# Twelve-stage decoder on eight cores: the linear attention of the second last stage gets its heads' result turned in 32 x 32 blocks, and every engine a new order list

## The chip, the cores and the metric

One Trainium2 chip, 8 cores. Each core computes 4 of the 32 batch entries, without any exchange between cores. The metric is the device time of the slowest core in microseconds (us).

## The reference

Four layers, each of a self attention, a cross attention and a feed-forward block with a residual and a layer norm behind it: 12 blocks in a row on x of 128 tokens by 128 features a batch entry, all in f32. The change is in block 11, the cross attention of layer 3, a small transformer with two linear attentions over 8 heads of 16 features:

```python
def _mhla(xq, xk, xv, Wq, Wk, Wv, Wo, masked):
    Q = jnp.einsum('bsq,hqd->bhsd', xq, Wq)
    K = jnp.einsum('bsq,hqd->bhsd', xk, Wk)
    V = jnp.einsum('bsq,hqd->bhsd', xv, Wv)
    ...
    A = jnp.einsum('bhsd,bhse->bhde', jax.nn.softmax(K / SCALE, axis=-1), V)
    Bm = jnp.einsum('bhsd,bhde->bhse', jax.nn.softmax(Q / SCALE, axis=-1), A)
    b, h, w, dd = Bm.shape
    Bm = Bm.reshape(b, w, h * dd)
    return Bm @ Wo.T
y = y + _mhla(y, y, y, Wq1, Wk1, Wv1, Wo1, masked=True)
y = _ln(y, g1, b1)
y = y + _mhla(y, mem, mem, Wq2, Wk2, Wv2, Wo2, masked=False)
y = _ln(y, g2, b2)
h = y @ E1.T @ D1.T
...
```

What matters is `Bm.reshape(b, w, h * dd)`. It isn't preceded by a transpose of heads and tokens. So row t' of the reshaped matrix, in place of token t' with its 8 heads, holds 8 neighbouring tokens of one head: row h * 16 + a holds tokens 8a to 8a + 7 of head h, each with 16 features. The product with Wo then sums over (token within the eight) and feature.

## The kernel before

Each core keeps its four batch entries t = 0 to 3 in SBUF and runs 12 stages: l0a, l0x, l0f, l1a, l1x, l1f, l2a, l2x, l2f, l3a, l3x, l3f. A stage is written as one generator for each engine and lane, cut into steps by `yield`. What follows what on an engine isn't decided by a scheduler at run time: the table `ORDER` (from L129) holds for each of TensorE, ScalarE, GpSimd and VectorE one list of words such as `l3x0` or `l2f1*2`, and `Core.run` takes one step of that generator for each word. Engines work through their lists in order and wait on semaphores at the head of a step, so a step that waits holds up everything behind it in that engine's list. Where two stages touch, the lists interleave them. SyncE loads the weights of a stage when the stage two before it is done (`sync_program`).

The change is in stage l3x, `factor_transformer`. It has four lanes, one for each batch entry, and each lane passes the class `FactorHeads` twice: m1 (self, masked) and m2 (over 77 context rows padded to 96). So there are eight passes. In a pass the engines do this, in order:

1. TensorE projects q, k and v (`pe_project`, L1913); VectorE takes maxima and subtracts them (`dve_low`, L1966 to L1977), ScalarE copies v and takes the exponentials, VectorE sums, inverts and scales k and q (`dve_normalize`, L1987 to L1991).
2. TensorE multiplies k by v (`pe_factor`, L1920) and transposes q (`pe_turn`, L1924). VectorE masks the product to its 8 diagonal blocks of 16 x 16 (`dve_factor`, L1995), ScalarE copies the transposed q (`act_turned`, L1953).
3. TensorE multiplies the two (`pe_heads`, L1930): partition = (head, feature), column = token. ScalarE copies this to `bT` (`act_heads`, L1957).
4. `spread_heads` (L1999) writes `lt`, 128 partitions x 1024 columns: for each of 8 token offsets r, the columns (head, a) hold `bT` of token 8a + r where the partition belongs to that head, and zero elsewhere. It runs on GpSimd for lanes 0 and 2, on VectorE for lanes 1 and 3 (`SPREAD_ON`).
5. TensorE sums over r 8 matmuls of 128 x 128 with the weight `l3x_wo`, which is laid out 8 times over the partitions (`pe_output`, L1936).
6. VectorE adds the residual (`add`, L2138) and takes the moments (L1570 to L1577), GpSimd the power -1/2 (L1593), VectorE scales (`scale`, L1582 and L1588), TensorE transposes (L2086), ScalarE copies (L2120), and the next pass or the small feed-forward block follows (L2091 to L2100).

In f32 each matmul shows as two records of the trace. The four lanes share 8 PSUM banks of 512 f32 columns: two banks for each lane, cut into quarters by `area(t, k)`, of which the first two of each bank are used.

Of the kernel before, what the change touches and what calls it, by code (L numbers as in the profile page):

```python
# [69 lines left out]
class Core:  # L70
# [41 lines left out]
    def run(self, engine, eng):  # L112
# [18 lines left out]
        l0a0*2 l0a1*2 l0x0 l0a0 l0a1 l0a0*2 l0x0 l0a1 l0x0 l0a0 l0a1 l0x1 l0x0*2 l0a1 l0x0 l0x1 l0x0 l0x1*3  # L131
        l0x0*3 l0x1*2 l0x0*3 l0x1 l0x0*2 l0x1 l0x0 l0x1*2 l0x0*3 l0x1 l0x0 l0x1*4 l0x0 l0x1 l0x0 l0x1 l0x0
        l0x1*2 l0x0*3 l0x1 l0x0*3 l0x1*3 l0x0 l0x1*6 l0f0*5 l0f1*3 ternary*2 l0f0 l0f1*2 ternary l0f0 ternary
        l0f1*2 l0f0*2 l0f1 l0x1 l0f1 l0f0*2 ternary l0f0 l0f1 l0x0 ternary*2 l0f1 ternary*2 l1a0 l0f1 l0f0
        l1a0*2 l1a1 l1a0 l1a1 l1a0 l1a1 l1a0*2 l1a1 l1a0*3 l1a1 l1a0*2 l1a1 l1a0 l1a1 l1a0*2 l1a1*2 l1a0 l1a1
        l0f1 l1a0 l1a1 l1a0 l1a1*5 l1a0*2 l1a1 l1a0*2 l1a1*4 l1a0 l1a1 l1a0 l1a1*2 l1x0*3 l1x1 l1x0 l1x1*3
        l1x0 l1x1 l1x0 l1a1 l1x0*4 l1x1*2 l1a0 l1x1 l1x0*2 l1x1*2 l1x0*4 l1x1 l1x0 l1x1*5 l1x0*2 l1x1 l1x0*2
        l1f0 l1x0 l1f0 l1x1*3 l1x0 l1x1*2 l1x0*2 l1f1*2 l1f0 l1x1 l1f0 l1x1 l1f1 l1f0 l1f1 l1f2*2 l2a0 l1f3*2
# [2427 lines left out]
```

## Time and profile before

| what | value |
|---|---|
| time, median of 3 runs | 547.68 us (521.49, 547.68, 576.79) |
| the profiled execution | 522.89 us, of which the span of the slowest core is 521.1 us |
| spans of the eight cores | 514.9 to 521.1 us |
| TensorE busy | 430.8 us, 83% |
| VectorE busy | 376.1 us, 72% |
| ScalarE busy | 193.3 us, 37% |
| GpSimd busy | 115.4 us, 22% |
| from HBM | 19.75 MB |

PE is TensorE's matmuls, PEld its weight loads, DVE VectorE, ACT ScalarE, POOL GpSimd. The page cuts the span into 40 slices of 13 us and gives the busy share of each in tenths:

```profile
PE   4369978999999999996459799799999997678742
DVE  4899888757557564788984798374665566996897
POOL 6044111010054402022544222000000012222211
PEclk9999999999999999989665899899999999996855
```

Stage l3x fills slices 34 to 39 of them. There TensorE isn't full, VectorE is at six to nine tenths, and GpSimd is at work.

### The profile page before, as it was taken

Reading aid. Unit: us, or ns where it says so; the run is one execution under the profiler, and the core shown is the slowest. Engines: PE = TensorE matmul, PEld = TensorE weight load, DVE = VectorE, ACT = ScalarE, POOL = GpSimd, SP = SyncE. Lnnn points to the kernel's source line nnn. Section 1 sums busy time; section 2 is a strip of 40 time slices with the busy share of each in tenths; the row PEclk is TensorE's granted clock in tenths of the full one; section 3 lists DMA queues with packets and bytes.
Section 4 is the critical chain, followed back from the end, with each engine's and each line's share of the span. In section 5 each row is a group of like instructions: output and inputs, shape, how many; then the busy total and the mean of one; then the engine's idle time right before and its main releaser. Section 6 shows DMA issues by size and latency. Waiting matters only on the chain.

```text
span 521.1 us, 8454 instructions; the slowest of 8 cores (514.9 to 521.1 us)
## 1 busy us (share of the span) xinstructions
PE 430.8 (83%) x3000; PEld 360.0 (69%) x3000; DVE 376.1 (72%) x1140; ACT 193.3 (37%) x440; POOL 115.4 (22%) x139
## 2 busy tenths in 40 slices
PE   4369978999999999996459799799999997678742
PEld 2137776778989889895247587688888986657402
DVE  4899888757557564788984798374665566996897
ACT  2215346354655454562232354542212214221331
POOL 6044111010054402022544222000000012222211
PEclk9999999999999999989665899899999999996855
DMA  7600040000030000200430004204000040000000
GB/s 194 205 0 1 1 92 1 0 3 1 1 137 26 3 0 1 77 1 1 135 100 1 2 0 141 103 1 163 1 2 0 19 137 2 1 1 0 2 0 21
DMA packets 10128, 20.55 MB, mean 39 GB/s; under 512 B 2502, under 2 KB 6278, under 8 KB 9574
## 3 DMA queue, kind: packets, MB, share of 16 engines
q1 hardware_dynamic: 10086, 20.01, 12.4%
q8 instruction: 24, 0.39, 0.3%
q14 instruction: 18, 0.15, 0.1%
HBM read 19.75 MB, written 0.26 MB: 38 GB/s over the span
## 4 chain that ended last, share of the span: by engine, by line
PE 57%; DVE 16%; issue 12%; DMA 5%; ACT 4%; POOL 2%; SPq 2%; PEld 1%; POOLq 1%; PEldq 1%; DVEq 1%; ACTq 0%
PE bank L1175 8%; PE bank L1104 4%; PE bank L1114 4%; PE bank L1124 4%; PE bank L1193 4%; PE bank L1145 3%; PE bank L1163 3%; DMA l2f_w_l2f_w<-in_l2f_w 2%; PE bank L599 2%; PE bank L862 2%; DMA w_l1a_out<-in_l1a_out 2%; PE bank L850 2%; PE bank L628 2%; PE bank L851 2%; PE bank L1936 2%
## 5 line engine op out<-in xcount | busy, mean ns | idle before, releaser
L944 DVE TENSOR_TENSOR l2f_h<-l2f_sg,bank 128x256 f32<-128x256 f32 x32 | 12.9, 419 | 17.4 <-ACT l2f_sg L895 17.2
L1936 PE MATMUL bank<-l3x_w_l3x_wo,l3x_lt 128*128 128x128 f32 x128 | 19.3, 314 | 3.2 <-POOL l3x_lt L1999 3.0
L895 ACT ACTIVATE l2f_sg<-bank 128x256 f32<-128x256 f32 x32 | 11.6, 383 | 26.3 <-PE bank L851 26.2
L1936 PEld LDWEIGHTS bank<-l3x_w_l3x_wo,l3x_lt 128*128 128x128 f32 x128 | 18.3, 227 | 3.8 <-POOL l3x_lt L1999 3.4
L850 PE MATMUL bank<-l2f_xT,l2f_w_l2f_w 128*128 128x256 f32 x64 | 20.2, 399 | 0.0
L862 PEld LDWEIGHTS bank<-l2f_w_l2f_w,l2f_h 128*128 128x128 f32 x128 | 17.6, 191 | 2.9 <-issue 1.1
L851 PE MATMUL bank<-l2f_xT,l2f_w_l2f_w 128*128 128x256 f32 x64 | 19.5, 388 | 0.0
L862 PE MATMUL bank<-l2f_w_l2f_w,l2f_h 128*128 128x128 f32 x128 | 18.6, 278 | 0.6 <-issue 0.3
L1347 DVE TENSOR_TENSOR l3a_w<-bank,w_const 128x512 f32<-128x512 f32 x16 | 10.2, 685 | 10.1 <-PE bank L1145 9.8
L628 PE MATMUL bank<-l0x_eT,l0x_v 96*128 96x128 f32 x128 | 16.2, 275 | 0.0
L628 PE MATMUL bank<-l2x_eT,l2x_v 96*128 96x128 f32 x128 | 16.1, 275 | 0.0
L1261 ACT ACTIVATE l1a_e<-l1a_e 128x512 f32<-128x512 f32 x16 | 9.9, 629 | 16.1 <-DVE l1a_e L1343 16.1
L628 PEld LDWEIGHTS bank<-l0x_eT,l0x_v 96*128 96x128 f32 x128 | 15.3, 192 | 0.0
L628 PEld LDWEIGHTS bank<-l2x_eT,l2x_v 96*128 96x128 f32 x128 | 15.2, 192 | 0.0
L1175 PEld LDWEIGHTS bank<-l1a_v,l1a_w 128*128 128x128 f32 x128 | 14.7, 192 | 0.5 <-issue 0.5
L1175 PE MATMUL bank<-l3a_v,l3a_w 128*128 128x65 f32 x128 | 14.9, 275 | 0.1
L1593 POOL TENSOR_TENSOR l3a_n_rstd<-l3a_n_ve,w_const 128x1 f32<-128x1 f32 x4 | 2.2, 562 | 57.1 <-DVE l3a_n_ve L1577 57.1
L1593 POOL TENSOR_TENSOR l1x_n_rstd<-l1x_n_ve,w_const 128x1 f32<-128x1 f32 x8 | 4.9, 618 | 44.9 <-DVE l1x_n_ve L1577 44.9
L1175 PE MATMUL bank<-l1x_v,l1x_w 96*128 96x65 f32 x128 | 14.9, 274 | 0.0
L1175 PEld LDWEIGHTS bank<-l3a_v,l3a_w 128*128 128x128 f32 x128 | 14.6, 192 | 0.3 <-issue 0.3
L1175 PE MATMUL bank<-l1a_v,l1a_w 128*128 128x65 f32 x128 | 14.8, 274 | 0.0
L1323 DVE COPY l1x_v<-bank 77x512 f32<-77x512 f32 x8 | 5.5, 687 | 12.8 <-PE bank L1124 12.8
(529 smaller groups left out, 1301.8 us busy)
## 6 DMA issues: line engine op xcount, KB each, us to landing
l2x_fb<-in_fside SPq DMA_DIRECT2D x4, 616.0 KB, 7.8
l2f_w_l2f_w<-in_l2f_w SPq DMA_DIRECT2D x1, 2048.0 KB, 10.2
w_l1a_qkv<-in_l1a_qkv SPq DMA_DIRECT2D x1, 1536.0 KB, 9.0
l1x_w_l1x_wkv<-in_l1x_wkv SPq DMA_DIRECT2D x1, 1024.0 KB, 5.3
l2f_w_l2f_w<-in_l2f_w SPq DMA_DIRECT2D x1, 1024.0 KB, 12.2
l3x_w_l3x_wo<-in_l3x_wo SPq DMA_DIRECT2D x2, 512.0 KB, 4.3
l1f_w_l1f_wide<-in_l1f_wide SPq DMA_DIRECT2D x1, 960.0 KB, 4.7
w_l1a_out<-in_l1a_out SPq DMA_DIRECT2D x1, 512.0 KB, 11.4
```

The source lines that it names most:

```text
L628: last = pe.matmul(bank[p][PV][:, 0:T], v[:, p, h * D:(h + 1) * D], eT[:, p, h, :], start=(h == 0), stop=(h == HEADS - 1))
L850: pe.matmul(pg(c, p)[0:m, :], wg, res.xT[:, p, :], start=True, stop=True)
L851: pe.matmul(pu(c, p)[0:m, :], wu, res.xT[:, p, :], start=True, stop=True).then_inc(hidden_done[p], 1)
L862: last = pe.matmul(ybank(y, p)[:, b * D:(b + 1) * D], h[:, p, c % buffers, b * T:(b + 1) * T], w, start=(k == 0 and b == 0), stop=(k == le ...
L1104: last = pe.matmul(bank[p][Q[half]][:, (c % 4) * T:(c % 4 + 1) * T], wq[:, c * 128:(c + 1) * 128], xT[:, p, :], start=True, stop=True)
L1114: last = pe.matmul(bank[p][KB[half]][:, (c % 4) * K:(c % 4 + 1) * K], wk[:, c * 128:(c + 1) * 128], src, start=True, stop=True)
L1124: pe.matmul(bank[p][V[half]][0:K, :], src, wv[:, half * 512:(half + 1) * 512], start=True, stop=True).then_inc(v_done, 1)
L1145: last[a] = pe.matmul(bank[p][2 * half + a][:, at * K:(at + 1) * K], whole[rows, p, f, :], padded[rows, p, f, :], start=(at == 0), stop=(k ...
L1163: last = pe.transpose(bank[p][EB[c]][0:K, j * T:(j + 1) * T], e[:, p, 4 * c + j, :], core.ident)
L1175: last = pe.matmul(bank[p][OB[c]][:, (h - h0) * (HD + 1):(h - h0 + 1) * (HD + 1)], w[:, p, place[h], :], v[:, p, h, :], start=True, stop=True)
L1193: last = pe.matmul(bank[p][Y][:, 0:D], oT[:, c, :], wo[:, c, :], start=(c == 0), stop=(c == 7 and not bias_row))
L1936: last = pe.matmul(self.area(t, 0), self.lt[:, t, r * T:(r + 1) * T], self.wo[:, r, :], start=(r == 0), stop=(r == self.R - 1))
```

## The change

Between the product of step 3 and the sum over heads of step 5, the change puts another layout:

- `am`, the masked factor, is written with each head's 16 columns in a block of 32 (`am[:, t, :, 0:16]`), and `qT` with the tokens regrouped as (r, a), each group of 16 in a block of 32. The other 16 columns are zero, from two new memsets of 128 x 1024 on GpSimd (L2040, L2041) in front of the one that was there.
- `pe_heads` now has qT as the stationary and am as the moving operand, and runs twice, for token offsets r 0 to 3 and 4 to 7: partition = (r, a), column = (head, feature), 256 columns each. It writes the halves of the two banks that were free (`wide`).
- `dve_turn_blocks` (L1996) transposes each of the two results in blocks of 32 x 32 on VectorE, straight from PSUM to `rows`, so that the partition becomes (r, feature) and the column (head, a).
- `pe_output` sums 2 matmuls in place of 8. `l3x_wo` is laid out in 2 x 128 columns in place of 8 x 128: 128 KB in place of 512 KB for each of the two.
- `act_heads`, `spread_heads`, `SPREAD_ON`, `bT`, `lt` and the constant `mask_h16` are gone.
- ScalarE's first step of a lane waits for the memsets too (`padded`).
- All four lists of `ORDER` are new, for all 12 stages, not for l3x alone.

```diff
     def pe_heads(self, pe, t):
...
-        pe.matmul(self.area(t, 3), self.am[:, t, :], self.qT[:, t, :], start=True, stop=True).then_inc(self.b_done, 1)
+        for u in range(2):
+            last = pe.matmul(self.wide(t, u), self.qT[:, t, 4 * u:4 * u + 4, :].rearrange("p r a -> p (r a)"),
+                             self.am[:, t, :, :].rearrange("p h d -> p (h d)"), start=True, stop=True)
+        last.then_inc(self.b_done, 1)
 
     def pe_output(self, pe, t):
-        engine = SPREAD_ON[t]
-        pe.wait_ge(self.spread[engine], SPREAD_ON[:t + 1].count(engine))
-        for r in range(self.R):
-            last = pe.matmul(self.area(t, 0), self.lt[:, t, r * T:(r + 1) * T], self.wo[:, r, :],
-                             start=(r == 0), stop=(r == self.R - 1))
+        pe.wait_ge(self.rows_ready, t + 1)
+        for u in range(2):
+            last = pe.matmul(self.area(t, 0), self.rows[:, t, u, 0, :], self.wo[:, u, :],
+                             start=(u == 0), stop=(u == 1))
         last.then_inc(self.y_done, 1)
...
-        act.activation(self.qT[:, t, :], self.area(t, 0), ACT.Copy).then_inc(self.qT_ready, 1)
-
-    def act_heads(self, act, t):
-        act.wait_ge(self.b_done, t + 1)
-        act.activation(self.bT[:, t, :], self.area(t, 3), ACT.Copy).then_inc(self.bT_ready, 1)
+        act.activation(self.qT[:, t, :, 0:T // self.R], self.area(t, 0).rearrange("p (a r) -> p r a", r=self.R),
+                       ACT.Copy).then_inc(self.qT_ready, 1)
...
-        dve.tensor_tensor(self.am[:, t, :], self.area(t, 2), self.core.mask_blk16, ALU.mult).then_inc(self.a_ready, 1)
-
-    def spread_heads(self, eng, t):
-        eng.wait_ge(self.bT_ready, t + 1)
-        eng.tensor_tensor(
-            self.lt[:, t, :].rearrange("p (r h a) -> p r h a", r=self.R, h=self.H),
...
+        dve.tensor_tensor(self.am[:, t, :, 0:self.E], self.by_head(self.area(t, 2)), self.by_head(self.core.mask_blk16),
+                          ALU.mult).then_inc(self.a_ready, 1)
+
+    def dve_turn_blocks(self, dve, t):
+        dve.wait_ge(self.b_done, t + 1)
+        for u in range(2):
+            last = dve.transpose(self.rows[:, t, u, :, :].rearrange("p x (h a) -> p h x a", h=self.H), self.wide(t, u))
+        last.then_inc(self.rows_ready, 1)
...
+            pool.memset(am[:, :, :, :], 0.0)
+            pool.memset(qT[:, :, :, :], 0.0)
             pool.memset(zT[:, :, :], 0.0).then_inc(padded, 1)
...
     "tensor": """
-        l0a0*2 l0a1*2 l0x0 l0a0 l0a1 l0a0*2 l0x0 l0a1 l0x0 l0a0 l0a1 l0x1 l0x0*2 l0a1 l0x0 l0x1 l0x0 l0x1*3
+        l0a0*2 l0x0 l0a1*2 l0x1 l0a0 l0a1 l0a0*2 l0a1 l0x0 l0x1 l0x0 l0a1 l0x0*2 l0x1 l0x0 l0x1 l0x0 l0x1
```

How the change moves instructions shows at three places. The first is VectorE's queue where lanes 0 and 1 end the heads of their first pass. `l3a_r` to `l3a_n_ve` is the layer norm of stage l3a for the last batch entry. Before:

```order
L1991 TENSOR_TENSOR l3x_q<-l3x_q,l3x_tot 128x128
L1368 TENSOR_TENSOR l3a_r<-l3a_y,w_x 128x128
L1570 BN_STATS l3a_n_bn<-l3a_r 128x6
L1574 BN_AGGR l3a_n_mv<-l3a_n_bn 128x2
L1577 TENSOR_SCALAR l3a_n_ve<-l3a_n_mv 128x1
L1995 TENSOR_TENSOR l3x_am<-bank,w_const 128x128
L1599 TENSOR_SCALAR w_x<-l3a_r,l3a_n_mv,l3a_n_rstd 128x128
L1995 TENSOR_TENSOR l3x_am<-bank,w_const 128x128
L1999 TENSOR_TENSOR l3x_lt<-l3x_bT,w_const 128x1024
L1966 TENSOR_REDUCE l3x_top<-bank 128x8
```

The same place of the change:

```order
L1986 TENSOR_TENSOR l3x_q<-l3x_q,l3x_tot 128x128
L1990 TENSOR_TENSOR l3x_am<-bank,w_const 128x8x16 x2
L1368 TENSOR_TENSOR l3a_r<-l3a_y,w_x 128x128
L1570 BN_STATS l3a_n_bn<-l3a_r 128x6
L1574 BN_AGGR l3a_n_mv<-l3a_n_bn 128x2
L1577 TENSOR_SCALAR l3a_n_ve<-l3a_n_mv 128x1
L1996 STREAM_TRANSPOSE l3x_rows<-bank 128x8x2x16 x2
L1599 TENSOR_SCALAR w_x<-l3a_r,l3a_n_mv,l3a_n_rstd 128x128
L1996 STREAM_TRANSPOSE l3x_rows<-bank 128x8x2x16 x2
L2129 TENSOR_TENSOR l3x_s<-bank,w_x 128x128
```

Both masked factors now stand ahead of the layer norm of l3a. One spread of 1024 columns on VectorE has become two pairs of transposes, since lane 0, whose spread was GpSimd's, is turned on VectorE too.

The second is TensorE's queue at the same place, from lane 1's first factor on. Before:

```order
L1920 MATMUL bank<-l3x_v,l3x_k 128x128
L1924 MATMUL bank<-w_ident,l3x_q 128x128
L2071 MATMUL bank<-w_ident,w_x 128x128 x2
L1930 MATMUL bank<-l3x_qT,l3x_am 128x128
L1913 MATMUL bank<-l3x_w_l3x_wq_284,l3x_xT 128x128
L1913 MATMUL bank<-l3x_w_l3x_wk_285,l3x_xT 128x128
L1913 MATMUL bank<-l3x_w_l3x_wv_286,l3x_xT 128x128
L1936 MATMUL bank<-l3x_w_l3x_wo_287,l3x_lt 128x128 x8
```

The same place of the change:

```order
L1916 MATMUL bank<-l3x_v,l3x_k 128x128
L1920 MATMUL bank<-w_ident,l3x_q 128x128
L1927 MATMUL bank<-l3x_am,l3x_qT 128x256 x4
L1934 MATMUL bank<-l3x_w_l3x_wo_287,l3x_rows 128x128 x2
L2063 MATMUL bank<-w_ident,w_x 128x128 x2
L1934 MATMUL bank<-l3x_w_l3x_wo_287,l3x_rows 128x128 x2
L1909 MATMUL bank<-l3x_w_l3x_wq_284,l3x_xT 128x128
```

The four products of 256 columns belong to lanes 0 and 1. The output sums of both lanes now stand ahead of the projections of lanes 2 and 3, and have 2 matmuls in place of 8.

The third is the start of the kernel on TensorE, where stage l0a computes its two lanes and l0x multiplies its first keys (L586, which needs the context and all weights of l0x). Before:

```order
L383 MATMUL bank<-l0a_w_l_wv,l0a_xT 128x128 x2
L2324 MATMUL bank<-bias_parts,pick 128x256
L315 MATMUL bank<-w_ident,w_x 128x128 x2
L379 MATMUL bank<-l0a_xT,l0a_w_l_wq 128x256
L380 MATMUL bank<-l0a_xT,l0a_w_l_wk 128x256
```

The same place of the change:

```order
L383 MATMUL bank<-l0a_w_l_wv,l0a_xT 128x128 x2
L2314 MATMUL bank<-bias_parts,pick 128x256
L586 MATMUL bank<-w_cT,l0x_w_l0x_wk 128x77
L315 MATMUL bank<-w_ident,w_x 128x128 x2
L379 MATMUL bank<-l0a_xT,l0a_w_l_wq 128x256
```

The first keys of l0x now stand ahead of the second lane of l0a.

## Rows read from the trace of the kernel before

**Rows 1.** Busy time of each engine in three stretches: ahead of l3x, l3x, l3f.
```profile
core 0: us, PE busy (x) PEld busy (x) DVE busy (x) ACT busy (x) POOL busy (x), PEclk, DMA share, GB/s
0.00:431.58 431.58, 374.43 (x2673) 318.04 (x2673) 303.23 (x873) 167.77 (x359) 93.76 (x114) 0.95 0.15 47
431.58:501.70 70.12, 49.38 (x292) 38.48 (x290) 56.95 (x212) 20.66 (x72) 19.31 (x21) 0.83 0.00 1
501.70:521.10 19.40, 7.03 (x39) 3.48 (x38) 15.94 (x58) 4.87 (x9) 2.29 (x4) 0.50 0.05 14
```

**Rows 2.** Waits on VectorE in 431 to 501.7: us in total, times, longest.
```profile
DVE l3x_s L2138 <- PE bank L1936: 4.1, 2, 3.6
DVE l3x_lt L1999 <- ACT l3x_bT L1957: 1.5, 1, 1.5
DVE l3x_am L1995 <- PE bank L1920: 1.1, 2, 0.6
```

**Rows 3.** Groups in 431 to 501.7: count | busy us, mean ns | idle before, releaser.
```profile
L1936 PE MATMUL bank<-l3x_w_l3x_wo,l3x_lt 128*128 128x128 f32 x128 | 19.3, 314 | 3.2 <-POOL l3x_lt L1999 3.0 <-DVE l3x_lt L1999 0.2
...
L1999 POOL TENSOR_TENSOR l3x_lt<-l3x_bT,w_const 128x1024 f32<-128x1024 f32 x4 | 9.8, 2449 | 14.8 <-ACT l3x_bT L1957 14.8
...
L1999 DVE TENSOR_TENSOR l3x_lt<-l3x_bT,w_const 128x1024 f32<-128x1024 f32 x4 | 8.1, 2024 | 1.6 <-ACT l3x_bT L1957 1.5
...
L1995 DVE TENSOR_TENSOR l3x_am<-bank,w_const 128x128 f32<-128x128 f32 x8 | 2.3, 283 | 1.1 <-PE bank L1920 1.1
```

**Rows 4.** Timeline of one pass from its heads' product on: start, us, engine.
```profile
452.08 0.46 PE L1930 MATMUL bank<-l3x_qT,l3x_am 128*128 128x128 f32 x2 [0.46 <-ACT l3x_qT L1953]
...
452.58 0.28 ACT L1957 ACTIVATE l3x_bT<-bank 128x128 f32<-128x128 f32 x1 [0.64 <-PE bank L1930]
...
452.93 2.45 POOL L1999 TENSOR_TENSOR l3x_lt<-l3x_bT,w_const 128x1024 f32<-128x1024 f32 x1 [4.83 <-ACT l3x_bT L1957]
...
454.75 0.78 DVE L1991 TENSOR_TENSOR l3x_k<-l3x_k,l3x_tot 96x128 f32<-96x128 f32 x1
...
455.44 2.05 PE L1936 MATMUL bank<-l3x_w_l3x_wo,l3x_lt 128*128 128x128 f32 x16 [1.53 <-POOL l3x_lt L1999]
```

**Rows 5.** Timeline, another spread on GpSimd, and output sums at a lower clock.
```profile
466.10 0.29 DVE L1991 TENSOR_TENSOR l3x_k<-l3x_k,l3x_tot 96x128 f32<-96x128 f32 x1
...
466.32 2.44 POOL L1999 TENSOR_TENSOR l3x_lt<-l3x_bT,w_const 128x1024 f32<-128x1024 f32 x1 [3.32 <-ACT l3x_bT L1957]
...
467.85 1.06 DVE L1991 TENSOR_TENSOR l3x_q<-l3x_q,l3x_tot 128x128 f32<-128x128 f32 x1
...
474.25 3.62 PE L1936 MATMUL bank<-l3x_w_l3x_wo,l3x_lt 128*128 128x128 f32 x16
```

**Rows 6.** Groups of VectorE over the whole span, by shape.
```profile
L1867 DVE TENSOR_TENSOR l2a_kv<-bank,w_const 128x256 f32<-128x256 f32 x2 | 0.8, 425 | 3.6 <-PE bank L1801 3.6
...
L944 DVE TENSOR_TENSOR l2f_h<-l2f_sg,bank 128x256 f32<-128x256 f32 x32 | 12.9, 419 | 17.4 <-ACT l2f_sg L895 17.2
...
L1323 DVE COPY l1a_v<-bank 128x512 f32<-128x512 f32 x8 | 5.4, 690 | 11.5 <-PE bank L1124 11.5
```

**Rows 7.** Timeline of TensorE in l2f: products of 256 columns, start to start.
```profile
344.58 0.59 PE L851 MATMUL bank<-l2f_xT,l2f_w_l2f_w 128*128 128x256 f32 x2
345.01 0.59 PE L850 MATMUL bank<-l2f_xT,l2f_w_l2f_w 128*128 128x256 f32 x2
```

**Rows 8.** Busy time in parts of l3x, columns as in rows 1.
```profile
450.00:460.00 10.00, 6.73 (x47) 5.45 (x48) 9.20 (x33) 2.62 (x11) 3.00 (x2) 1.00 0.01 2
460.00:470.00 10.00, 6.87 (x42) 5.34 (x41) 9.44 (x39) 3.22 (x15) 3.54 (x3) 0.90 0.00 0
470.00:480.00 10.00, 9.08 (x48) 8.34 (x47) 5.43 (x16) 1.11 (x4) 3.55 (x3) 0.59 0.00 0
...
490.00:501.70 11.70, 4.34 (x14) 1.56 (x14) 10.38 (x48) 2.06 (x6) 3.40 (x6) 0.58 0.00 0
```

**Rows 9.** A memset on GpSimd, from the groups of the span.
```profile
L1073 POOL MEMSET l1x_w<- 96x4096 f32 x1 | 3.5, 3520 | 0.0
```

**Rows 10.** Timeline of GpSimd ahead of l3x.
```profile
424.32 0.52 POOL L2047 MEMSET l3x_zT<- 96x512 f32 x1
...
429.52 0.58 POOL L1593 TENSOR_TENSOR l3a_n_rstd<-l3a_n_ve,w_const 128x1 f32<-128x1 f32 x1 [4.68 <-DVE l3a_n_ve L1577]
```

**Rows 11.** Timeline of the kernel's start.
```profile
7.55 0.43 SPq L2352 DMA_DIRECT2D l0x_w_l0x_wp<-in_l0x_wp  x1
...
10.48 0.63 PE L315 MATMUL bank<-w_ident,w_x 128*128 128x128 f32 x2
...
15.79 0.29 DVE L437 TENSOR_SCALAR l0a_q<-l0a_q 128x256 f16<-128x256 f32 x1
...
19.89 0.95 DVE L1461 TENSOR_REDUCE row_part<-w_l1a_qkv 128x6 f32<-128x768 f32 x1 [1.22 <-DMA w_l1a_out<-in_l1a_out]
```

**Rows 12.** DMA issues: KB each, median us to landing.
```profile
l3x_w_l3x_wo<-in_l3x_wo SPq DMA_DIRECT2D x2, 512.0 KB, 4.3
...
l0x_w_l0x_wp<-in_l0x_wp SPq DMA_DIRECT2D x1, 64.0 KB, 4.8
```

More of the change, by code:

```diff
@@ L1885, with __init__ @@
 class FactorHeads:
-    H, E, R = 8, 16, 8
-    def __init__(self, core, st, name, area, buffers, masked, keys):
-        self.core, self.area, self.masked, self.K = core, area, masked, keys
+    H, E, R, BLOCK = 8, 16, 8, 32
+    def __init__(self, core, st, name, area, wide, buffers, masked, keys):
+        self.core, self.area, self.wide, self.masked, self.K = core, area, wide, masked, keys
         self.wq, self.wk, self.wv, self.wo = (core.w[f"l3x_w{k}{name[1]}"] for k in "qkvo")
-        self.q, self.k, self.v, self.top, self.tot, self.am, self.qT, self.bT, self.lt = buffers
+        self.q, self.k, self.v, self.top, self.tot, self.am, self.qT, self.rows = buffers
         self.proj_done = st.sem(f"{name}_proj_done")
@@ L1905, in __init__ @@
         self.q_turned, self.qT_ready = st.sem(f"{name}_q_turned"), st.sem(f"{name}_qT_ready")
-        self.b_done, self.bT_ready = st.sem(f"{name}_b_done"), st.sem(f"{name}_bT_ready")
-        self.spread = {engine: st.sem(f"{name}_spread_{engine}") for engine in ("vector", "gpsimd")}
+        self.b_done, self.rows_ready = st.sem(f"{name}_b_done"), st.sem(f"{name}_rows_ready")
         self.y_done = st.sem(f"{name}_y_done")
@@ L2049, in _ @@
         core.wait_load(pool, "const")
-        for k, m in enumerate((m1, m2)):
-            if SPREAD_ON[t] == "gpsimd":
-                yield
-                m.spread_heads(pool, t)
+        for k in range(2):
             yield
@@ L2159, in _ @@
             m.dve_factor(dve, t)
[L2160 to L2162 removed]
+            yield
+            m.dve_turn_blocks(dve, t)
             yield
@@ L2306, in set_up @@
     const = core.load_first("const", [P, d["const"].shape[1]], "const")
-    for name in ("mask_h8", "mask_blk8", "band", "tril", "mask_h16", "mask_blk16", "diag_mask", "pieces", "mhalf", "iota8"):
+    for name in ("mask_h8", "mask_blk8", "band", "tril", "mask_blk16", "diag_mask", "pieces", "mhalf", "iota8"):
         core.const[name] = const[:, CONSTANTS[name][0]:CONSTANTS[name][1]]
     core.mask_h8, core.mask_blk8, core.tril = (core.const[k] for k in ("mask_h8", "mask_blk8", "tril"))
-    core.mask_h16, core.mask_blk16, core.diag_mask = (core.const[k] for k in ("mask_h16", "mask_blk16", "diag_mask"))
+    core.mask_blk16, core.diag_mask = (core.const[k] for k in ("mask_blk16", "diag_mask"))
     core.pieces, core.mhalf, core.iota8 = (core.const[k] for k in ("pieces", "mhalf", "iota8"))
@@ L2489, in lay_out @@
             add(f"l3x_w{t}{k}", "l3x", a[f"L3_xattn_W{t}{k}"].transpose(1, 0, 2).reshape(128, 128))
-        wo = a[f"L3_xattn_Wo{k}"].reshape(128, 8, 16).transpose(2, 1, 0)
-        add(f"l3x_wo{k}", "l3x", np.broadcast_to(wo[None], (8, 16, 8, 128)).reshape(128, 8, 128))
+        wo = np.zeros((4, 32, 2, 128), np.float32)
+        wo[:, 0:16] = a[f"L3_xattn_Wo{k}"].reshape(128, 2, 4, 16).transpose(2, 3, 1, 0)
+        add(f"l3x_wo{k}", "l3x", wo.reshape(128, 2, 128))
         add(f"l3x_e{k}", "l3x", a[f"L3_xattn_E{k}"].T)
```

150 lines of the change are left out of this document (72 added, 78 removed).

## The prediction, written before the run

> **What bounds the kernel now.** I read the busy time by stretch first. Ahead of l3x TensorE works 374.43 of 431.58 us and so has 57.2 us of idle time; it is the bound there. In l3x the order turns over: 70.12 us, of which VectorE works 56.95 and TensorE 49.38. VectorE has 13.2 us of idle time, GpSimd and ScalarE have 50 [rows 1]. In the parts of l3x, VectorE works 9.20 and 9.44 us of ten in the second quarter, TensorE 9.08 of ten from 470 on at a clock of 0.59, and VectorE 10.38 of 11.70 at the end [rows 8]. So the stage is one of VectorE with a piece of TensorE's in it. Then the waits of VectorE: the largest is 4.1 us of the residual add behind the output sums (L1936), then 1.5 us of a spread behind the copy bT, and 1.1 us of the masked factor behind TensorE [rows 2]. The groups of the stage say what stands behind the first: 128 records of L1936 with 19.3 us of work, themselves 3.2 us late, nearly all behind GpSimd's spreads [rows 3]. Last the timeline of one pass: heads at 452.08, copy to 452.86, spread from 452.93 to 455.38, output sums to 457.49 [rows 4]. That is 5.4 us in a chain over four engines, which four lanes hide for the most part and the last lane of a round doesn't.
>
> **What goes.** VectorE: 4 spreads of 2.024 us, 8.1 us. GpSimd: 4 of 2.449 us, 9.8 us, on an engine that has idle time; what they cost is the chain. ScalarE: 8 copies of 0.28 us, also only chain [rows 3, 4]. TensorE: in a pass 16 records of L1936 in 2.05 us [rows 4], now 4 records, a quarter, 0.51. Against that, heads: 2 records of 128 columns at a start-to-start time of about 2.05/16 = 0.13 each, 0.26, become 4 of 256 columns. Two of these take 0.43 us from start to start [rows 7], so 0.86. A pass saves 2.05 + 0.26 − 0.51 − 0.86 = 0.94 us of TensorE, eight save 7.5 us.
>
> There is a smaller thing with GpSimd's spreads. Normalizing (L1991) takes 0.29 us beside nothing, but 0.78 and 1.06 us beside a spread, and both long ones end 0.15 us after the spread does: 455.53 against 455.38, 468.91 against 468.76 [rows 4, 5]. VectorE is held by GpSimd there. 0.49 + 0.77 = 1.3 us, which go with the spread.
>
> **What is added.** VectorE gets 16 transposes of 128 x 256 f32 out of PSUM. No transpose of VectorE stands in the trace. The nearest rows are other operations out of PSUM with 256 columns, 0.419 and 0.425 us [rows 6]. The low bound is the masked factor with 128 columns, 0.283 us [rows 3]; the high one the copy of 512 columns, 0.690 us [rows 6]. That is 16 times 0.283, 0.42 and 0.690: 4.5, 6.7 or 11.0 us. I take 6.7, since the number of columns is the same and the three rows lie on one line, about 1.06 ns a column over 0.15 us; the 32 x 32 blocks and the scattered writing are what may make it dearer.
>
> By the Trainium skill, VectorE: DVE Perf Modes, section The three transpose paths, a VectorE transpose of 128 x 128 in bf16 takes 311 ns. Beside the 283 ns of the row with as many columns that is 28 ns more, so an estimate for 256 columns is 419 + 28 = 447 ns, 7.2 us for 16, and the sum below would end at 515.1 in place of 514.6.
>
> The masked factor writes 8 pieces of 16 columns with gaps and stays 128 x 128: between 0 and 0.14 us more for each (the 256 columns' price), 0 to 1.1 us for eight. I take 0, since the count of elements stays. The copy of qT reads with a stride on ScalarE, which has 50 us free; taken at 0.
>
> Two memsets of 128 x 1024 go ahead of the one at 424.32. 4096 columns take 3.52 us [rows 9], so 1024 take 0.88, two 1.8. The old one then ends near 426.6. What covers it: l3x begins on TensorE at 431.58, and GpSimd's next work, the power for l3a, starts at 429.52 [rows 1, 10]. So 0, as long as the new order doesn't put them later; without that cover it is 1.8 us. The weights `l3x_wo` fall from 2 x 512 KB to 2 x 128 KB. They land in 4.3 us and nothing in l3x waits for a DMA [rows 2, 12]: 0.
>
> The chain of a pass from its heads on becomes: heads 0.86, 0.1 to the next engine (0.04 and 0.07 there now, [rows 4]), two transposes 0.84, 0.06, output sums 0.51: 2.4 us in place of 5.4. It is 3.0 us shorter, and two engines are in it. What gets worse: a lane of GpSimd's spread now needs VectorE's queue. In the first order list the transposes of lane 0 stand behind the start of l3a's last layer norm, L1368 to L1577, and lane 1's behind its end, L1599. If TensorE's product is late, all of these are not held, but lane 2's maxima behind them are, and TensorE then waits for that lane's k. The price is that of the wait it replaces at most.
>
> **The sum.** VectorE's ledger in l3x: −8.1 for spreads, +6.7 for transposes, −1.3 for the hold, −4.1 and −1.5 for waits whose causes go (of the longest wait for L1936, 3.6 us, the shorter chain takes 3.0, and the 0.94 us that TensorE saves in the pass ahead of it takes the rest; the other wait was for bT, which is gone) [rows 2, 3]. That is −8.3. The wait of 1.1 for the factor stays. 522.9 − 8.3 = **514.6 us**. With transposes at 4.5 it is 512.4, at 11.0 it is 518.9. If new waits eat all 5.6, it is 520.2.
>
> **The rest of the order.** All lists are new from l0a on. At the start l0x's first keys (L586) stand ahead of lane 1's turn (L315). They need the last weights, issued at 7.55 and landing 4.8 us later, 12.35, where L315 ran at 10.48: 1.9 us late on lane 1. VectorE is busy until about 16 and waits 1.22 us for a DMA later [rows 11, 12], so 0 to 1.1 us come through; I take 0. For the rest, between two orders of the same work, the idle 57.2 us can shrink or grow. A tenth of it either way, some 6 us, is the bound; I take 0, since nothing in the lists favours a side.
>
> **How it stands to the times.** The profiled execution is 522.89 us, near the lowest of three; the median is 547.68, 4.7% above. The prediction is for executions like the profiled one, the thresholds below are 2% of 522.9, which is also what a measurement here can tell from no change: 512.4 and 533.4.
>
> **The rivals.**
> 1. *The order gains elsewhere, or l3x gives more (chance 0.24).* For it: the 57.2 us idle, and VectorE's 13.2 in l3x, of which I only take 5.6. Half of the other 7.6 gone too gives 514.6 − 3.8 = 510.8; a tenth of the idle time ahead gives 514.6 − 5.7 = 508.9. Against: VectorE's part of 490 to 501.7 is a chain of layer norms and small products which the change doesn't touch [rows 8]. Time 509 to 511.
> 2. *TensorE's clock falls and gives half back (0.18).* The clock is 1.00 in 450 to 460, 0.59 in 470 to 480 and 0.58 at the end, where TensorE works only 4.34 of 11.70 us; the same 16 records take 2.05 us at the one and 3.62 at the other [rows 4, 5, 8]. With 7.5 us less work TensorE could be granted the low level (1.2 GHz) in more of the stage. Of 2.4 us of chain, 1.4 are TensorE's; doubled in eight passes that is 11 more, of which I put a little under a half on the path: 5. Time 519.6.
> 3. *The other side: a transpose in 32 x 32 blocks is far dearer than its columns (0.06).* Place: L1996, on the engine that bounds the stage. The gain is gone when 16 of them cost 6.7 + 8.3 = 15 us, 0.94 us each. Slower by 2% (10.5 us more) needs 1.59 each. With 1.2 us each it is 514.6 + 16 x 0.78 = 527.1. Against: the 690 ns for twice the columns.
> 4. *It doesn't do what it says: l3x's length isn't set by the heads at all (0.05).* The lanes hide the chain, and what VectorE wins it waits for TensorE's low clock from 470 on, where TensorE works 9.08 of 10. Then 522.9 minus little: 521 to 523.
>
> **How the numbers follow.** My own forecast has 0.47, with a range of its own of 512.4 to 518.9 from the transposes' two bounds. The range for 8 in 10 leaves out half of rival 3 and the lower part of rival 1: 508 to 523. Faster by over 2% (below 512.4): nearly all of rival 1, 0.22, and of my own the low end with a low transpose and little new waiting, 0.09: 0.31. Slower by over 2% needs 1.59 us a transpose or an order that loses over 10 us: 0.04. Within 2%: 0.65.
>
> **What would show it.** In the trace of after: VectorE's busy time in l3x at 57 − 8.1 + 6.7 − 1.3 = 54.3 us, L1996 x16 at 0.42 us, L1986 nowhere over 0.4; the residual add's wait for output sums under 1 us; heads to end of output sums 2.4 us in a pass; the stage 62 us long in place of 70.12; TensorE busy 42 us in it at a clock near 0.83. Ahead of l3x the start of the stage should stand at 431.6 within 4 us, with PE busy 374. Wrong is the prediction if L1996 takes over 0.9 us, if the stage stays at 70 with idle time on VectorE for TensorE, or if l3x starts more than 6 us earlier or later: then the order lists, not the heads, made the time.

## The result, and the profile of the changed kernel

The changed kernel takes 544.67 us (median of 4 runs, 539.3 to 547.26), the kernel before 534.96 us (4 runs beside them, 521.49 to 576.79). The ratio is 1.045, 95% interval 1.030 to 1.061: **slower**, where 514.6 us and 508 to 523 were forecast. Two of those four are over 530 us. The comparison leaves out executions in which one die is clearly behind the other, but not those in which two cores of each die are, and these make up the times of the change here: with the ratio as it stands, executions of the change in which TensorE's clock is low are held against two of the kernel before in which it isn't.

The cores show where the time is. First the spans and the mean granted clock, of the change:

```profile
core 0: 513.2 us, clock 0.900
core 1: 516.3 us, clock 0.909
core 2: 539.8 us, clock 0.835
core 3: 531.3 us, clock 0.848
core 4: 519.2 us, clock 0.907
core 5: 517.3 us, clock 0.909
core 6: 541.7 us, clock 0.832
core 7: 536.2 us, clock 0.858
```

Four cores are at 513 to 519 us, as fast as or faster than the kernel before (514.9 to 521.1). The pairs 2, 3 and 6, 7 are at 531 to 542. The windows of core 0 (columns as in [rows 1]), cut where core 6's clock changes and where l3x begins and ends:

```profile
0.00:118.30 118.30, 87.63 (x531) 69.67 (x532) 92.70 (x290) 44.32 (x96) 30.38 (x39) 0.91 0.20 55
118.30:276.80 158.50, 138.05 (x1089) 119.17 (x1091) 109.52 (x301) 72.79 (x147) 43.74 (x49) 0.93 0.13 40
276.80:432.00 155.20, 147.01 (x1050) 128.35 (x1051) 101.10 (x282) 49.96 (x117) 22.03 (x28) 0.95 0.13 43
432.00:493.10 61.10, 43.49 (x212) 30.55 (x212) 53.16 (x224) 19.04 (x65) 9.45 (x17) 0.80 0.00 1
493.10:513.20 20.10, 6.82 (x38) 3.40 (x38) 16.20 (x58) 4.98 (x9) 2.22 (x4) 0.50 0.05 13
```

and of core 6, with its last cuts at its own l3x:

```profile
0.00:118.30 118.30, 86.84 (x516) 69.35 (x518) 92.59 (x290) 44.44 (x96) 30.00 (x39) 0.88 0.20 55
118.30:276.80 158.50, 154.25 (x1040) 136.86 (x1042) 89.42 (x231) 67.06 (x133) 31.73 (x37) 0.78 0.07 20
276.80:458.90 182.10, 158.29 (x1115) 136.76 (x1116) 124.65 (x351) 56.74 (x130) 34.05 (x40) 0.91 0.16 53
458.90:521.60 62.70, 45.21 (x212) 31.40 (x212) 53.32 (x224) 19.06 (x65) 9.45 (x17) 0.76 0.00 1
521.60:541.70 20.10, 6.83 (x38) 3.40 (x38) 16.18 (x58) 4.96 (x9) 2.23 (x4) 0.50 0.05 13
```

Up to 118.3 us both cores do the same work in nearly the same time. Then core 6 has a clock of 0.78 where core 0 has 0.93, with TensorE busy 154.25 of 158.50 us, and falls behind. Inside that stretch the records grant 0.81, but for short falls to 0.5, from 118 or 119 us to 276 or 278 on each of the four slow cores, and on no other. Four microseconds of it, core 0 and then core 2 of the same die:

```profile
150.00:154.00 4.00, 4.00 (x45) 3.19 (x45) 2.32 (x4) 0.80 (x2) 3.48 (x3) 1.00 0.02 4
150.00:154.00 4.00, 4.00 (x25) 3.31 (x24) 0.18 (x2) 2.47 (x6) 0.00 (x0) 0.81 0.00 0
```

The level is neither of TensorE's two usual ones (1.2 and 2.4 GHz, shown as 0.5 and 1.0). The same products are longer there; groups between 118.3 and 276.8 us, core 0:

```profile
L1175 PE MATMUL bank<-l1a_v,l1a_w 128*128 128x65 f32 x128 | 14.8, 274 | 0.0
```

and core 6:

```profile
L1175 PE MATMUL bank<-l1a_v,l1a_w 128*128 128x65 f32 x128 | 17.5, 305 | 0.0
```

By the last writes of x in each stage, core 6 ends l0f at 113.8 (core 0: 112.8), l1a at 191.8 (180.6) and l1x at 278.8 (253.1): 25.7 us behind there, 28.5 at the end. l3x, where the change was made, isn't slower on any core: 61.1 us on core 0 against 70.1 before [rows 1].

Now l3x itself on core 0. Its groups:

```profile
L1927 PE MATMUL bank<-l3x_am,l3x_qT 128*128 128x256 f32 x32 | 9.8, 447 | 0.5 <-ACT l3x_qT L1951 0.5
L1996 DVE STREAM_TRANSPOSE l3x_rows<-bank 128x256 f32<-128x256 f32 x16 | 6.1, 421 | 0.8 <-PE bank L1927 0.7
L1934 PE MATMUL bank<-l3x_w_l3x_wo,l3x_rows 128*128 128x128 f32 x32 | 5.8, 308 | 1.8 <-DVE l3x_rows L1996 1.8
```

its waits on VectorE, against [rows 2]:

```profile
DVE l3x_s L2129 <- PE bank L1934: 0.8, 2, 0.4
...
DVE l3x_top L1961 <- PE bank L1909: 0.8, 1, 0.8
DVE l3x_rows L1996 <- PE bank L1927: 0.7, 1, 0.7
```

and two passes from the heads on, against [rows 4]:

```profile
450.64 1.91 PE L1927 MATMUL bank<-l3x_am,l3x_qT 128*128 128x256 f32 x4
...
453.19 0.77 DVE L1996 STREAM_TRANSPOSE l3x_rows<-bank 128x256 f32<-128x256 f32 x2
...
454.57 0.70 PE L1934 MATMUL bank<-l3x_w_l3x_wo,l3x_rows 128*128 128x128 f32 x4
...
455.11 1.03 PE L1927 MATMUL bank<-l3x_am,l3x_qT 128*128 128x256 f32 x4
...
456.25 0.77 DVE L1996 STREAM_TRANSPOSE l3x_rows<-bank 128x256 f32<-128x256 f32 x2
...
457.08 0.71 PE L1934 MATMUL bank<-l3x_w_l3x_wo,l3x_rows 128*128 128x128 f32 x4 [0.94 <-DVE l3x_rows L1996]
```

A transpose takes 0.421 us where 0.42 was forecast. The second pass takes 2.7 us (455.11 to 457.79) where 2.4 was forecast, and was 5.4; the first takes 4.6 us (450.64 to 455.27), with 0.6 us between its heads and its transposes and 0.6 us more ahead of its output sums. The longest wait for the output sums is 0.4 us where it was 3.6. That fall can't all be put down to the change: when the kernel before ran again (a1 below), it was 0.4 us on five of its eight cores, core 0 among them:

```profile
DVE l3x_s L2138 <- PE bank L1936: 1.1, 4, 0.4
```

### The profile page after: what moved, and what is told of

It is laid out like the page before. It is cut to its first block, busy times and chain, and to the rows that moved or that the text cites. A ratio compares the mean times of both kernels' runs of the same rounds, so it can differ in the third digit from the quotient of the medians.

```text
span 541.7 us, 8294 instructions; the slowest of 8 cores (513.2 to 541.7 us)
## 1 busy us (share of the span) xinstructions
PE 451.4 (83%) x2917; PEld 377.8 (70%) x2920; DVE 376.2 (69%) x1152; ACT 192.3 (35%) x432; POOL 107.5 (20%) x137
## 4 chain that ended last, share of the span: by engine, by line
PE 61%; DVE 20%; issue 10%; DMA 3%; POOL 2%; ACT 2%; SPq 1%; POOLq 1%; DVEq 0%; ACTq 0%
PE bank L1175 8%; PE bank L1104 4%; PE bank L1124 4%; PE bank L1114 4%; PE bank L1193 4%; PE bank L862 4%; PE bank L1163 3%; PE bank L850 3%; PE bank L1145 3%; PE bank L851 3%; PE bank L628 2%; DMA l2f_w_l2f_w<-in_l2f_w 2%; PE bank L1134 2%; PE bank L1183 2%; PE bank L599 2%
## 5 line engine op out<-in xcount | busy, mean ns | idle before, releaser
L850 PE MATMUL bank<-l2f_xT,l2f_w_l2f_w 128*128 128x256 f32 x64 | 19.3, 383 | 0.0
L1175 PE MATMUL bank<-l1x_v,l1x_w 96*128 96x65 f32 x128 | 19.1, 322 | 0.0
L851 PE MATMUL bank<-l2f_xT,l2f_w_l2f_w 128*128 128x256 f32 x64 | 19.0, 379 | 0.0
L1175 PEld LDWEIGHTS bank<-l1x_v,l1x_w 96*128 96x128 f32 x128 | 18.9, 238 | 0.0
L1175 PE MATMUL bank<-l1a_v,l1a_w 128*128 128x65 f32 x128 | 17.5, 305 | 0.0
L1175 PEld LDWEIGHTS bank<-l1a_v,l1a_w 128*128 128x128 f32 x128 | 17.4, 223 | 0.0
L315 PE MATMUL bank<-w_ident,w_x 128*128 128x128 f32 x16 | 4.3, 363 | 15.2 <-DVE w_x L1599 6.5
L1341 DVE TENSOR_REDUCE l1a_top<-bank 128x4 f32<-128x512 f32 x16 | 10.9, 683 | 6.8 <-PE bank L1150 6.8
L529 POOL TENSOR_TENSOR l0x_kspread<-l0x_kT,w_const 128x1232 f32<-128x1232 f32 x4 | 9.0, 2258 | 28.3 <-ACT l0x_kT L680 28.3
```

What stands on the lines that cost most here:

```text
L850: pe.matmul(pg(c, p)[0:m, :], wg, res.xT[:, p, :], start=True, stop=True)
L851: pe.matmul(pu(c, p)[0:m, :], wu, res.xT[:, p, :], start=True, stop=True).then_inc(hidden_done[p], 1)
L1175: last = pe.matmul(bank[p][OB[c]][:, (h - h0) * (HD + 1):(h - h0 + 1) * (HD + 1)], w[:, p, place[h], :], v[:, p, h, :], start=True, stop=True)
```

## The experiments

Their common question: does the clock of 0.81 come from the chip's condition (A), or do the new lists ahead of l3x bring it on (B)? All ratios below are to the kernel before beside them, on the same chip. "Start of l3x" is the first transpose of its input on TensorE, "l3x" from there to its last write of x, both as means over the eight cores of the profiled execution.

**The kernel before and the change, again.** No edit.

> The kernel before, once more, for the span and clock of each core in every execution. Theory A (chance: the lower clock that four cores of the change showed in their middle stages comes from the chip's state, whatever the order): in some of five executions some cores are at 530 to 545 us with a mean clock under 0.87, as often as in the change. Theory B (the new order lists of the stages ahead of l3x bring it on): no or hardly any core of this kernel is above 525 us, all clocks at 0.89 to 0.92.

> The change, once more. Theory A: a share of cores at 530 to 547 us like that of the kernel before in the same job, and the undisturbed cores at 510 to 519 us, some 3 us below those of the kernel before. Theory B: in each execution two to six cores at 530 to 547 us with a clock of 0.83 to 0.87, so that the slowest core stays at 539 to 547 us while the kernel before is at 522.

**The lists crossed.** All engines' lists are cut at their first step of l3x; the halves fit together.

```diff
-ORDER[engine] = change[engine]
+ORDER[engine] = before[engine][:first_l3x] + change[engine][first_l3x:]   # new heads, old lead (a3)
+ORDER[engine] = change[engine][:first_l3x] + before[engine][first_l3x:]   # old heads, new lead (a4)
```

> The code of the change; its order lists are those of the kernel before up to each engine's first step of l3x, and those of the change from there on. Theory B: no core with the low clock in the middle, slowest core 513 to 518 us (the gain in l3x alone, 4 to 8 us under 522.9). Theory A: as disturbed as the other three.

> The code of the kernel before; its order lists are those of the change up to each engine's first step of l3x, and its own from there on. Theory B: slow as the change and a little more, 543 to 552 us, with cores at a clock of 0.83 to 0.87. Theory A: as disturbed as the other three, and where it is quiet within 2 us of 522.9.

Executions over 530 us, and the rest. Every one of those in this table has cores at a mean clock of 0.83 to 0.88 (one pair or more), except two of the kernel before: at 575.98 and 581.48 us, all four cores of a die have 0.76 to 0.81 there. They are of another kind, and no trace shows where their time goes.

| kernel | over 530 us | ratio of the others | start of l3x | l3x |
|---|---|---|---|---|
| before, beside them | 4 of 23 | | | |
| a1, before again | 3 of 12 | 1.002 (0.998 to 1.006) | 429.7 | 68.6 |
| a2, change | 6 of 8 | lowest 518.8 us | 433.3 | 60.0 |
| a3, new heads, old lead | 2 of 7 | 0.984 (0.979 to 0.989) | 429.0 | 60.4 |
| a4, old heads, new lead | 9 of 13 | 1.007 (1.002 to 1.012) | | |

With the old lead 9 of 42 executions are over 530 us, 7 of them of the kind with pairs; with the new one 15 of 21, all of that kind, whichever heads they have. In this comparison the lead decides how often, as B has it. B as it was written down (hardly any such core with the old lead) is wrong, and so is A. The profiled execution of a4 has the stretch of 0.81 on cores 0, 1, 4 and 5, again from 118 to about 278 us, in stages that a4 shares with the change and not with a3. Core 0 of it, and core 2, which isn't hit:

```profile
118.30:278.00 159.70, 154.32 (x1050) 136.97 (x1049) 90.70 (x237) 67.30 (x134) 32.34 (x38) 0.79 0.07 20
118.30:278.00 159.70, 140.81 (x1107) 123.05 (x1106) 110.43 (x303) 73.19 (x147) 44.30 (x50) 0.91 0.12 39
```

Two things are separate from that. The new heads with their list give 8 to 10 us in l3x, and the new lead takes some 5 us back even on cores without 0.81: l3x starts at 433 to 434 us with it, in three profiles of the change, and at 427 to 430 with the old one, in six. a4's lowest, 526.8 us, is in line with that; within 2 us of 522.9 was expected.

**The heads alone.** Old lists throughout, only with what the new steps need.

```diff
 "scalar":  -2 words per lane of l3x      # act_heads is gone
 "gpsimd":  -2 words for lanes 0 and 2    # spread_heads is gone
 "vector":  +2 words for lanes 0 and 2    # dve_turn_blocks, between factor and add
```

> The code of the change with the order lists of the kernel before throughout. Only what must be is altered: the steps that are gone are taken out (two per lane on ScalarE, two for lanes 0 and 2 on GpSimd), and the two new turns of lanes 0 and 2 on VectorE stand 6 tenths of the way from the masked factor to the residual add. Heads alone: by the sum of the prediction 514.6 to 516 us. The rival (the gain in l3x comes from the new lists there, not from the heads): 520 to 524 us.

Ratio 0.993 (0.990 to 0.996), median 520.54 us; l3x takes 66.2 us as a mean. The new heads alone give 2.4 to 4.8 us of l3x (68.6 and 71.0 in two profiles of before); the new list behind them gives another 6. That is what was expected of the rival, 520 to 524 us. VectorE's windows over l3x say where the 6 us are, here core 0 of b3:

```profile
426.30:493.60 67.30, 45.01 (x213) 31.32 (x211) 53.43 (x223) 18.79 (x64) 9.51 (x17) 0.80 0.00 1
```

| kernel (means of eight cores) | VectorE busy in l3x | VectorE idle in l3x |
|---|---|---|
| before, and a1 | 57.8, 57.6 | 13.2, 10.9 |
| b3, new heads, old order | 53.4 | 12.7 |
| a3, new heads, new list | 53.2 | 7.2 |

The heads take the work away, and the list takes the idle time. In b3 no wait of VectorE for output sums is left on any core, but others come in their place, on core 0 2.8 us for the factor and 2.5 us for the projections. A short chain is worth only what the order makes of it. (Where b3 has the two new turns was chosen by hand; another place could give more.)

**Is VectorE the bound of l3x?** a3 with each pair of transposes done a second time, into a spare tile that nothing reads.

```diff
+        for u in range(2):
+            last = dve.transpose(self.core.spare[:, u, :, :]..., self.wide(t, u))
         for u in range(2):
             last = dve.transpose(self.rows[:, t, u, :, :]..., self.wide(t, u))
```

> New heads with the old lead (516.4 us before), and in each pass the two transposes are done a second time into a spare tile: 16 more of 0.42 us on VectorE, 6.7 us. If VectorE bounds l3x, the time is 5 to 7 us longer than with 16, 521.5 to 523.5 us. If the lanes' chain or TensorE bounds it, under 3 us longer, 516.5 to 519.5.

Ratio 0.995 (0.992 to 0.998) against a3's 0.984, each to the kernel before beside it: 5.9 us of 524 more for 6.7 us of work. The windows of core 0 over l3x, a3 as run again beside other kernels (c4 below), and b4:

```profile
428.30:488.30 60.00, 42.47 (x213) 29.94 (x212) 53.06 (x223) 19.07 (x65) 9.44 (x17) 0.84 0.00 1
```

```profile
428.00:496.80 68.80, 47.10 (x213) 32.45 (x211) 58.53 (x240) 19.12 (x65) 9.48 (x17) 0.75 0.00 1
```

VectorE's work in the stage rises by 5.5 us, the stage by 8.8, and TensorE's clock in it is 0.75 in place of 0.84; how much of the other 3.3 us is the clock isn't shown. Longer lanes can't be the reason: a lane has two passes, so its own chain is only 1.5 us longer (two pairs of 0.77). So VectorE bounds l3x, in the sense that more work on it comes through in full. It isn't full itself, and how much of the stage it stands idle is set by the order, as b3 shows.

Over 530 us are 1 of 13 executions of b3 (544.51 us, one pair) and 1 of 12 of b4 (576.43 us, of the other kind, here with all eight cores at 0.77 to 0.82).

**Which part of the lead?** The same cut at the first step of l1a instead. There the halves fit together but for one word `ternary` on GpSimd and three words `l0f0` on VectorE, which are taken out or put in at the cut.

> The code of the change. Lists of the change up to each engine's first step of l1a, those of the kernel before from there to the first step of l3x, those of the change from l3x on. Theory B1 (the new order of stages l0a to l0f brings on the granted clock of 0.81 that begins 118 us after the start): 6 of 10 executions or more have cores with a mean clock under 0.87 and are at 530 to 540 us, and l0f ends at 113 to 115 us in place of 111. Theory B2 (the order from l1a on does it): as the run with the whole old lead, 1 or 2 in 10, median 513 to 518 us.

> The code of the change. Lists of the kernel before up to each engine's first step of l1a, those of the change from there on. Theory B1: 1 or 2 of 10 executions disturbed, median 515 to 519 us, since l0f ends at 111 again and only what the later stages' order costs stays. Theory B2: 6 of 10 or more at 535 to 545 us.

Over 530 us: 1 of 6 and 2 of 6, before 1 of 23. The one of b1 is of the other kind (577.04 us, a whole die at 0.76 to 0.79), the two of b2 aren't. The rest: 0.988 (0.983 to 0.993) and 0.986 (0.981 to 0.992), neither clear of a3's 0.984, so by the ratio no loss is shown for either half. Neither half is shown to be the trigger.

**What the new lead costs on an undisturbed core.** The profile shows one cause. Waits of TensorE from 60 to 112 us, core 0, change:

```profile
PE bank L315 <- DMA l0f_w_l0f_sd<-in_l0f_sd: 2.4, 1, 2.4
PE bank L862 <- DVE l0f_r L960: 1.8, 2, 1.5
```

and SyncE's issue of that transfer, change:

```profile
73.55 0.43 SPq L2351 DMA_DIRECT2D l0f_w_l0f_sd<-in_l0f_sd  x1
```

and before:

```profile
70.52 0.43 SPq L2361 DMA_DIRECT2D l0f_w_l0f_sd<-in_l0f_sd  x1
```

l0f's weights are loaded when stage l0a is over, and it is over when each engine has taken its last, empty step of l0a. In ScalarE's new list the last `l0a1` stands behind the first `l0f` steps. The transfers go 3 us later and TensorE stands still for 2.4 us near 77 (2.2 to 3.0 on the eight cores). Its clock from 74 to 92 us is then 0.75, as a mean over the cores, in place of 0.85, and l0f ends at 114 us in place of 111.4 (means). c2 moves those last steps of l0a, and nothing else, on all engines; ScalarE's:

```diff
-        l0a0 l0a1 l0a0 l0a1 l0a0 l0a1 l0a0*2 l0x0 l0a1 l0x1 l0a1 l0x0 l0x1 l0x0*7 l0x1 l0x0*3 l0x1*3 l0x0*3
-        l0x1*5 l0x0 l0a0 l0x0*2 l0x1 l0x0 l0x1 l0x0*2 l0x1*3 l0x0 l0x1*2 l0x0 l0x1*4 l0f0*2 ternary l0f1
-        l0a1 l0f0 l0f1*2
+        l0a0 l0a1 l0a0 l0a1 l0a0 l0a1 l0a0*3 l0x0 l0a1 l0x1 l0a1*2 l0x0 l0x1 l0x0*7 l0x1 l0x0*3 l0x1*3
+        l0x0*3 l0x1*5 l0x0*3 l0x1 l0x0 l0x1 l0x0*2 l0x1*3 l0x0 l0x1*2 l0x0 l0x1*4 l0f0*2 ternary l0f1 l0f0
+        l0f1*2
```

c1 and c4 are the change and a3 again, on the same chip; c3 moves every stage's last steps so, in a3.

> The change, a third time, for how often cores fall to the clock of 0.81 on this chip. Theory B (its lists ahead of l3x bring it on): 6 of 10 executions or more with such cores, median 538 to 546 us. Theory A (the chip's state): no more often than the kernel before beside it. Undisturbed executions at 518 to 520 us by both.

> The change, with one thing moved: the last step of each lane of l0a, which only tells SyncE that the stage is over, stands right behind the lane's last work on every engine, in place of 67 to 70 us into the span. Theory C (the late weights of l0f, for which TensorE waits 2.4 us, are what the new lists cost in l0): they are issued near 35 us, L315 waits for no DMA, l0f ends at 110 to 111.5 us in place of 113 to 115, and undisturbed executions are 2.5 to 3.5 us shorter, 515 to 516.5 us. Without theory C: l0f ends at 113 or later and the time stays at 518 to 520. Whether cores fall to 0.81 as often as in the change: if the trigger lies in that stall and the low clock behind it, seldom; else as often.

> New heads, old lists ahead of l3x, new lists from there on (516.4 us before), and the last step of each lane moved in the same way in all stages. What waits for DMA or for the end of a stage begins sooner: 0 to 3 us less, 513.5 to 516.5 us. If transfers then collide with something nearer, 517 or more.

> The same kernel as a3, again, beside the other three on one chip. 514 to 517 us undisturbed by every theory. Theory B: 1 to 3 of 10 executions with cores at 0.81. Theory A: as many as in the change.

The one execution of c4 over 530 us is of the other kind (570.25 us, a whole die at 0.77), those of c1 and c3 aren't.

| kernel | over 530 us | ratio of the others | l0f ends | l1a ends |
|---|---|---|---|---|
| before, beside them | 0 of 20 | | | |
| c1, change | 1 of 9 | 0.992 (0.989 to 0.995) | 114.0 | 181.7 |
| c2, l0a's end early | 0 of 6 | 0.988 (0.985 to 0.991) | 112.6 | 180.3 |
| c3, all ends early | 6 of 12 | 0.994 (0.990 to 0.998) | 110.7 | 186.6 |
| c4, new heads, old lead | 1 of 7 | 0.982 (0.978 to 0.985) | 111.2 | 178.6 |

c2: the transfers start at 34 to 37 us, TensorE has no wait for DMA left from 60 to 112 us, and l0f ends 1.4 us earlier of the 3 expected. The rest doesn't come back: TensorE's next instruction then waits for VectorE. On core 2 of c2:

```profile
PE bank L1530 <- DVE w_x L1599: 3.2, 1, 3.2
```

So the late weights cost part of what l0f loses, and the order of the last l0x and first l0f steps, by which TensorE waits for VectorE next, the rest. That the execution as a whole gets shorter isn't shown: by its median c2 is 1.7 us below c1, but the two intervals overlap, and the same pair run again (d4 and d1 below) differs by 0.2 us. c3 went wrong: l0f ends early as hoped, but l1a takes 76 us in place of 67, with TensorE waiting 5.0 us for one exponential of ScalarE. Its undisturbed executions are at 519 to 522 us where 513.5 to 516.5 was hoped for. Moving steps that do nothing isn't free, because other programs wait at them. And c3 is the second kernel that has many executions with pairs at 0.83 to 0.88, where its neighbours on the same chip have one in 22 (and the kernel before none in 20).

**Once more, four of them on one chip:**

> The change, a fourth time, beside three relatives on one chip, to count the executions with cores at the clock of 0.81. Theory B: more often than the kernel before beside it, 2 in 10 or more; on a chip like the first two of this study 7 in 10.

> As b1: new lists up to l1a only. Theory B1 (the order of l0 is the trigger): as often disturbed as d1. Theory B2 (the order from l1a on): as seldom as the kernel before. Undisturbed executions 516 to 518 us by both.

> As b2: old lists up to l1a, new from there. Theory B2: as often disturbed as d1. Theory B1: as seldom as the kernel before. Undisturbed 515 to 517 us by both.

> As c2: the change with the end of l0a told early. Theory D (the stall of TensorE near 77 us and the low clock behind it set off the clock of 0.81 at 118 us): as seldom disturbed as the kernel before. Otherwise as often as d1. Undisturbed 516.5 to 519 us by both.

Over 530 us: d1 1 of 6, d2 0 of 6, d3 1 of 7, d4 0 of 6, before 0 of 11. The rest: 0.989 (0.985 to 0.993), 0.989, 0.985 and 0.990. The three theories can't be told apart here, since the change itself was hardly touched. It ran on the chip of a1 to a4, where it had 6 of 8: so the order isn't enough to bring the clock of 0.81 on, and something that differs between the two comparisons is needed too. Adding b and d, executions of the kind with pairs come to 0 of 12 with only l0 new and 3 of 13 with only the rest new, and those of c2 and d4 to 0 of 12: too few for a verdict on any of them.

Without 0.81, l3x starts at 433.3 us with both halves new, 433.3 with l0 new, 431.1 with the rest new, 428.6 with none (c4). The costs of the halves, 4.7 and 2.5 us, don't add up to that of both, 4.7; two profiles of the change are 1.0 us apart themselves (c1: 434.3).

## Why the prediction was wrong

- **What bounds l3x: right.** VectorE, as b4 shows.
- **Removed and added work: right.** VectorE's busy time in l3x is 53.2 us on core 0 (forecast 54.3), TensorE's 43.5 us (forecast 42), a transpose 0.421 us, as in the row of the other operations of 256 columns. The two long operations of L1991 are gone (292 ns mean, on L1986). The estimate from the Trainium skill, VectorE: DVE Perf Modes, section The three transpose paths, was 447 ns; the measurement decides against it.
- **Waits: right in size, wrong in cause.** −5.6 us was forecast, on the ground that the shorter chain ends them. VectorE's idle time in l3x falls from 13.2 to 7.9 us on core 0 and to 6.8 on cores that take 59.9 us, and the stage is 60 us in place of 68.6 to 71.0, where 62 was forecast. But with the shorter chain and the old order the idle time is 12.7 us, where it was 13.2 and 10.9: the waits for output sums go and others take their place. The prediction had this as the case in which new waits eat all 5.6 us, 520.2 us or a gain of 2.7, and b3 gains 3.6 us (ratio 0.993). The fall comes from the new list of l3x, for which no term stood in the sum. That the forecast of the stage came out nevertheless is luck in this part. The wait of 3.6 us itself, from which it was worked out, is absent on five cores of a1.
- **Start of the kernel: not the loss that was feared.** L586 ahead of L315 was to delay lane 1 by 0 to 1.1 us, taken as 0; l0a ends at 34 to 35 us in place of 36.3 (means). The loss is at the next seam, from a step the prediction didn't price: the empty last step of l0a, at which SyncE waits.
- **"The rest of the order ... I take 0": the step that failed.** Without 0.81 the new lead costs some 5 us, inside the 6 us that were named as a bound, so that the change is at 0.989 to 0.992 of before: 518.4 and 519.2 us in two further comparisons, inside the range. With 0.81 it costs some 23 us more (539 to 547 us against 519), and in the runs compared at first every execution of the change had such cores. For a level between the two the prediction had no term at all. Two of the three times of the kernel before that it had in hand, 547.68 and 576.79 us, were of executions far above the profiled one; it set them aside and forecast for executions like the profiled one, and gave slower by over 2% a chance of 0.04. Its rival on the clock looked for a fall to the low level in l3x, where the clock is 0.76 to 0.84, as before (0.77 to 0.85). The sign that it had named for the order lists did come: l3x starts at 452 to 459 us on the four slow cores, 20 us and more later than the forecast 431.6.
- **The rival on the other side** was a dear transpose. It fell; the slower result came by another way.

What the traces show of the clock of 0.81 is its place (118 to 278 us, in stages l1a to l1f; TensorE is busy 97% of that time on core 6, and 87% on core 0, which isn't hit), its cores (a pair at once, in some executions two or three pairs) and its price (some 23 us). What sets it off is shown only in part: in one comparison the lead decides between 7 of 42 and 15 of 21, and in a later one on the same chip the change has it in 1 of 6. The Trainium skill, TensorE: Matmul & The Clock Gate, section Seeing it yourself, the note on the peak-current limiter, says that the clock goes to 13/16 on a whole die once three of its cores run dense matmuls. The level agrees, 13/16 being 0.8125. That it takes a whole die doesn't: in the two profiled executions one pair of a die is hit and the other isn't, and most executions, with the same instructions on all eight cores, aren't hit at all. That a current limit is the cause here is an argument from that level, and no run tested it. Which steps of the lead matter stays open, also why c3 is hit so often.

The best version of these is a3: new heads, old lists ahead of l3x, new ones from there on. Its ratios are 0.984 and 0.982, medians 516.42 and 514.37 us.

## What to carry to other kernels

A change of order lists is a change of every stage: cut the lists at the stage that was edited and time the halves apart before crediting or blaming the edit. In a program on all cores, look at the clock of each core in each stage before any busy time; a level between the usual two in a stage that wasn't touched can outweigh all that was gained. Steps that do no work but tell another queue that a stage is over belong to the order too, as they decide when the next weights are issued. And when a wait is long in the profile of one core, see whether it is there on the others and in a second execution before its whole length goes into a sum: a shorter chain ends that wait, but in the old order others took its place.

## What the runs showed of the hardware that I had not expected

TensorE was granted 0.81 for 158 us on pairs of cores, while the other two cores of the same die had 1.0 for nearly all of the same stages (0.98 over 150 to 250 us). How often that happens differs from one comparison to the next, on one chip too (the change: 6 of 8 executions, later 1 of 6), and with the order of instructions (15 of 21 against 7 of 42). A 32 x 32 block transpose of 128 x 256 f32 out of PSUM, written in pieces of 16, costs VectorE 0.421 us, no more than a plain operation of that width.
